# Four stacked graph layers on one core: folded product columns, two buffers per load, high parts first

### What does this kernel compute?

```python
# layer 0: attention over the edges
q, k, v = x @ Wq.T + bq, x @ Wk.T + bk, x @ Wv.T + bv
w = adj * exp(q @ k.T);  x = LN(x + (w / w.sum(2)) @ v)
# layer 1: additive attention, three hops
Xw = x @ Wv + bv; sj = Xw @ aw[:d]; si = Xw @ aw[d:]
T = adj * exp(leaky_relu(sj[None, :] + si[:, None] + ab, 0.2));  T = T / (T.sum(-1) + 1e-12)
x = LN(x + relu(sum over k of (T^k x) @ Wk[k] + bk[k]))
# layer 2: two hypergraph convolutions over H = (adj != 0), weights w = first row of adj
#   out = D^-1 H B^-1 H^T (x @ W.T) + b;  relu and a layer norm between them
x = LN(x + hconv(layer_norm(relu(hconv(x, W1, b1)), gamma, beta), W2, b2))
# layer 3: mean aggregation
x = LN(relu(concat([x, (adj @ x) / max(deg, 1e-6)]) @ W.T))  # plus the residual x
```

### Which lines change?

- The part of the scores that one bias contributes becomes a per-row number: a column of the value product (`v`, now 258 columns) gives one number for each row of the transposed scores, which ScalarE adds as the bias of the exponential; the four `row_rep` matmuls are gone. ScalarE's exponential becomes two instructions and gets a small one before it (`ccol`).
- Layer 1's two numbers become two more columns of the third hop's product (`y2`, 258 columns). `si` and `sj` are gone; `scol` copies and scales the columns, and two transposes (`siT`) spread one of them over the rows. `lk` becomes two instructions.
- Products are begun with the terms that need only the high part that comes late (`high_terms`), and ended with the rest (`low_terms`). The count of matmuls is not changed by this.
- `xT`, `x`, the three copies of `adj` and the output tile have two buffers, each with its own semaphore, and a load waits for the release of the tile two graphs back instead of one.
- The lists of all engines are rewritten; `uT` and `u2` go from the end of a tick to the start of the next, as does `ag`. Prologue loads and folds are reordered.

```diff
         def run(op, lag):
             m = k - lag
             if 0 <= m < B:
-                op(m % G, lambda ago=0: m + 1 - ago, lambda ago=0: 16 * (m + 1 - ago))
+                op(m % G, lambda ago=0: m + 1 - ago, lambda ago=0: 16 * ((m - ago) // 2 + 1))
...
-        wk_hi, wk_lo = sb("wk_hi", [P, DT, K, D], F32R), sb("wk_lo", [P, DT, K, D], F32R)
+        v_hi, v_lo = sb("v_hi", [P, DT, DY], F32R), sb("v_lo", [P, DT, DY], F32R)
...
-        row_rep = sb("row_rep", [P, DT, P], F32R)
...
-        sj_bc = sb("sj_bc", [P, D])
...
             def weights(done, *pairs):
                 with nc.allow_non_contiguous_dma(reason="weight vectors as columns, once"):
                     for dst, src in pairs:
...
             def load_xT(m):
-                sp.wait_ge(s["xT_lo"], m)
+                freed(sp, s["xT_lo"], m - 1)
                 load("xT", xT, ld_xT, m)
 
             def load_x(m):
-                sp.wait_ge(s["z0"], m)
+                freed(sp, s["z0"], m - 1)
                 load("x", x, ld_x, m)
 
             def load_A0(m):
-                sp.wait_ge(s["pT"], m)
-                sp.wait_ge(s["HTw"], m)
+                freed(sp, s["pT"], m - 1)
+                freed(sp, s["HTw"], m - 1)
...
 
-            for k in range(B + 5):
+            for k in range(B + 6):
                 reload(k, load_xT, 0)
+                turn(k, store, 6)
+                reload(k, load_A0, 0)
+                reload(k, load_x, 1)
                 reload(k, load_A3, 3)
-                turn(k, store, 5)
-                reload(k, load_A0, 0)
-                reload(k, load_x, 0)
                 reload(k, load_A1, 1)
-            sp.wait_ge(stored, 16 * B)
+            for q in range(2):
+                sp.wait_ge(stored[q], 16 * (B // 2))
 
         @block.gpsimd
...
             def tick(run, k):
                 run(xT_lo, 0)
+                run(aT_lo, 4)
+                run(rs1, 2)
+                run(rs2, 3)
+                run(x2_lo, 2)
+                run(yf_lo, 3)
                 run(u_lo, 2)
+                run(rs3, 3)
+                run(T, 1)
                 run(xb, 0)
-                run(aT_lo, 3)
-                run(T, 1)
-                run(rs3, 3)
                 run(T_lo, 1)
-                run(r_lo, 2)
-                run(w1_lo, 1)
-                run(rs4, 4)
                 run(pT, 0)
                 run(pT_lo, 0)
-                run(rs1, 1)
-                run(rs2, 2)
-                run(x2_lo, 1)
+                run(rs4, 4)
+                run(w1_lo, 1)
+                run(r_lo, 2)
                 run(rs0, 0)
...
             def eT(g, at, loaded):
                 act.wait_ge(s["sT_ps"], at())
-                act.activation(E0[:, :, :], bank(0, 1), ACT.Exp, bias=bqbk[:, 0:1]).then_inc(s["eT"], 1)
+                act.wait_ge(s["ccol"], at())
+                for j in range(NT):
+                    last = act.activation(E0[:, j, :], bank(0, 1)[:, j], ACT.Exp, bias=c_col(g)[:, j:j + 1])
+                last.then_inc(s["eT"], 1)
 
             def v_hi_step(g, at, loaded):
                 act.wait_ge(s["v_ps"], at())
-                high_part(Y0[:, 0, :, 0:D], bank(0, 0), "v_hi")
+                act.activation(c_col(g), ps[0][:, :, D], ACT.Identity, bias=bqbk[:, 0:1]).then_inc(s["ccol"], 1)
+                high_part(Y0[:, 0, :, 0:D], ps[0][:, :, 0:D], "v_hi")
 
             def pT_hi(g, at, loaded):
...
 
+            def zs(g, at, loaded):
+                act.wait_ge(s["siT_ps"], at())
+                for t in range(NT):
+                    last = act.activation(E1[:, t, :].rearrange("p (b n) -> p b n", b=2), ps[1][:, :, DY:DY + P],
+                                          ACT.Relu, bias=sj_col(g)[:, t:t + 1])
+                last.then_inc(s["zs"], 1)
+
             def y2_hi(g, at, loaded):
-                act.wait_ge(s["y2_ps"], at())
-                high_part(Y1[:, 0, :, 0:D], bank(1, 1), "y2_hi")
-
-            def zs(g, at, loaded):
-                act.wait_ge(s["si_ps"], at())
-                act.wait_ge(s["sjc"], at())
-                for t in range(NT):
-                    last = act.activation(E1[:, t, :], bank(1, 0)[:, 0], ACT.Relu, bias=sj_col(g)[:, t:t + 1])
-                last.then_inc(s["zs"], 1)
+                act.wait_ge(s["lk"], at())
+                high_part(Y1[:, 0, :, 0:D], ps[1][:, :, 0:D], "y2_hi")
...
             def tick(run, k):
                 run(xT_hi, 0)
-                run(outp, 5)
-                run(HTb_step, 1)
-                run(x2, 2)
-                run(x2_hi, 2)
-                run(ya_sb, 4)
-                run(G_hi_step, 1)
-                run(yf_hi, 3)
                 run(x1, 1)
                 if k == 1:
                     layer3_high()
+                run(ya_sb, 4)
                 run(wbc, 1)
                 run(x1T_hi, 1)
+                run(x2, 2)
+                run(x2_hi, 2)
+                run(yf_hi, 3)
+                if k == 0:
+                    act.wait_ge(p_done, 4)
+                run(v_hi_step, 0)
+                run(zs, 1)
                 run(u_hi, 2)
-                if k == 0:
-                    act.wait_ge(p_done, 2)
+                run(aT_hi, 3)
+                run(y2_hi, 1)
+                run(e1, 1)
                 run(t_hi, 0)
                 if k == 0:
                     layer1_high()
-                run(zs, 1)
-                run(y2_hi, 1)
-                run(aT_hi, 3)
-                run(e1, 1)
+                run(x3, 3)
                 run(r, 2)
                 run(T_hi, 1)
-                run(y1_sb, 1)
-                run(x3, 3)
-                run(r_hi, 2)
-                run(sq, 2)
-                run(x3T_hi, 3)
-                run(w1_hi_step, 1)
-                run(v_hi_step, 0)
+                run(eT, 0)
                 if k == 0:
                     layer2_high()
-                if k == 0:
-                    act.wait_ge(p_done, 4)
-                run(eT, 0)
+                run(y1_sb, 1)
+                run(x3T_hi, 3)
+                run(sq, 2)
+                run(pT_hi, 0)
+                run(r_hi, 2)
+                run(w1_hi_step, 1)
+                run(HTb_step, 0)
                 run(yb_hi, 3)
-                run(pT_hi, 0)
-
-            walk(B, tick, 6)
+                run(outp, 4)
+                run(G_hi_step, 0)
+
+            walk(B, tick, 5)
 
         @block.vector
         def _(dve):
...
-            def sj(g, at, loaded):
-                dve.wait_ge(s["x1"], at())
-                freed(dve, s["e1"], at(1))
-                for t in range(NT):
-                    last = dve.scalar_tensor_tensor(K1[:, t, :], X1[:, t, :], 1.0, sj_bc[:, :],
-                                                    ALU.mult, ALU.mult, accum_out=sjraw(g)[:, t:t + 1])
-                last.then_inc(s["sjr"], 1)
-                dve.wait_ge(s["sjr"], at())
-                for t in range(NT):
-                    dve.tensor_scalar(sj_col(g)[:, t:t + 1], sjraw(g)[:, t:t + 1], e_const[:, 0:1], None, ALU.add)
-                for t in range(NT):
-                    last = dve.tensor_scalar(sj_fifth(g)[:, t:t + 1], sjraw(g)[:, t:t + 1], e_const[:, 0:1], 0.2,
-                                             ALU.add, ALU.mult)
-                last.then_inc(s["sjc"], 1)
+            def scol(g, at, loaded):
+                dve.wait_ge(s["y2_ps"], at())
+                dve.tensor_copy(si_col(g), ps[1][:, :, D + 1])
+                dve.tensor_scalar(sj_col(g), ps[1][:, :, D], e_const[:, 0:1], None, ALU.add)
+                dve.tensor_scalar(sj_fifth(g), ps[1][:, :, D], e_const[:, 0:1], 0.2, ALU.add, ALU.mult)\
+                    .then_inc(s["sjc"], 1)
 
...
             def lk(g, at, loaded):
                 dve.wait_ge(s["zs"], at())
-                dve.scalar_tensor_tensor(K1[:, :, :], E1[:, :, :], 4.0,
-                                         bank(1, 0)[:, 0:1].to_broadcast([P, NT, N]), ALU.mult, ALU.add)\
-                    .then_inc(s["lk"], 1)
+                freed(dve, s["e1"], at(1))
+                for t in range(NT):
+                    last = dve.scalar_tensor_tensor(K1[:, t, :].rearrange("p (b n) -> p b n", b=2),
+                                                    E1[:, t, :].rearrange("p (b n) -> p b n", b=2), 4.0,
+                                                    ps[1][:, :, DY:DY + P], ALU.mult, ALU.add)
+                last.then_inc(s["lk"], 1)
 
             def y0_sb(g, at, loaded):
...
             def tick(run, k):
+                run(v_lo_step, 0)
+                run(u, 2)
+                run(z3, 3)
+                run(lk, 1)
+                run(stats3, 3)
+                run(y2_lo, 1)
                 run(HT_step, 0)
-                run(lk, 1)
-                run(y2_lo, 1)
                 run(t_lo, 0)
                 if k == 0:
-                    score_weights()
                     layer1_operands()
                     layer1_biases()
                     layer1_weights()
```

(213 more changed lines are left out.)

212 lines of the change are left out of this document (108 added, 104 removed).

### Where does the old version spend its time?

The page is one execution under the profiler, slowest core; times in us unless marked ns, Lnnn a source line. Parts: engine busy times, 40 slices in busy tenths (PEclk is TensorE's granted clock), DMA queues, the critical chain, the costliest instruction groups (busy, mean ns, idle before and its releaser), DMA issues.

```text
span 1037.4 us, 22601 instructions
## 1 busy us (share of the span) xinstructions
PE 976.7 (94%) x7996; PEld 964.5 (93%) x7996; DVE 844.6 (81%) x3096; ACT 705.9 (68%) x1382; POOL 686.4 (66%) x713
## 2 busy tenths in 40 slices
PE   5678999999999999999999999999999999999773
PEld 4678999999999999999999999999999999999763
DVE  6567788889888888898888888988888888888643
ACT  3346777777777777777777777777777777777532
POOL 2246677777777777777777777777777777777532
PEclk9789999999999999999999999999999999999987
DMA  7011111222111112221111122212111222111000
GB/s 226 23 42 42 42 38 46 62 62 62 52 57 57 42 42 62 62 62 52 59 54 42 42 62 62 63 52 62 52 42 42 62 62 63 52 51 32 21 21 20
DMA packets 59087, 55.85 MB, mean 54 GB/s; under 512 B 6368, under 2 KB 58592, under 8 KB 58976
## 3 DMA queue, kind: packets, MB, share of 16 engines
q1 hardware_dynamic: 58976, 54.42, 17.5%
HBM read 46.02 MB, written 8.39 MB: 52 GB/s over the span
## 4 chain that ended last, share of the span: by engine, by line
PE 88%; DVE 4%; ACT 2%; issue 2%; POOL 2%; SPq 1%; DMA 1%; ACTq 0%; POOLq 0%; DVEq 0%
PE ps L1003 75%; PE ps L1067 4%; PE ps L1010 3%; PE ps L1107 3%; PE ps L1064 1%; SPq L250 1%; PE ps L1179 1%; DVE K L821 1%; PE ps L1101 1%; DMA b_bc<-in_b 1%; POOL RB L324 1%; DVE sm L726 0%; PE ps L1016 0%; ACT X L431 0%; ACT RB L426 0%
## 5 line engine op out<-in xcount | busy, mean ns | idle before, releaser
L1003 PE MATMUL ps<-Y,RB 128*128 128x258 f32 x1152 | 157.6, 286 | 10.8 <-POOL RB L324 6.4
L1003 PEld LDWEIGHTS ps<-Y,RB 128*128 128x128 f32 x1152 | 145.2, 191 | 11.9 <-POOL RB L324 7.9
L1003 PE MATMUL ps<-wk_hi,RA 128*128 128x256 f32 x768 | 148.6, 282 | 1.4 <-DVE Y L741 1.4
L328 POOL TENSOR_TENSOR sm<-sm,minus_half 128x2 f32<-128x2 f32 x128 | 101.8, 796 | 49.6 <-DVE sm L737 49.6
L1003 PEld LDWEIGHTS ps<-wk_hi,RA 128*128 128x128 f32 x768 | 123.2, 189 | 1.8 <-DVE Y L741 1.8
L431 ACT ACTIVATE X<-Z,sm 128x256 f32<-128x256 f32 x192 | 104.8, 599 | 16.4 <-POOL sm L330 16.4
L1003 PE MATMUL ps<-w_hi,RA 128*128 128x256 f32 x512 | 104.0, 286 | 5.0 <-DVE RA L741 5.0
L1003 PE MATMUL ps<-wk_lo,RA 128*128 128x256 f32 x384 | 108.4, 282 | 0.0
L324 POOL TENSOR_TENSOR RB<-E,RB 128x512 fp32r<-128x512 f32 x64 | 83.1, 1299 | 32.1 <-ACT RB L426 32.1
L324 POOL TENSOR_TENSOR RL<-R,RH 128x1024 fp32r<-128x1024 f32 x32 | 76.5, 2391 | 39.5 <-ACT RH L426 39.4
L726 DVE BATCH_NORM_STATS2 sm<-Z 128x6 f32<-128x256 f32 x256 | 95.8, 416 | 2.3
(11 more groups left out here) (180 smaller groups left out, 3182.3 us busy)
## 6 DMA issues: line engine op xcount, KB each, us to landing
A<-in_adjT SPq DMA_DIRECT2D x96, 256.0 KB, 2.8
xT<-in_xT SPq DMA_DIRECT2D x32, 256.0 KB, 2.7
x<-in_x SPq DMA_DIRECT2D x32, 256.0 KB, 2.8
out_x<-O SPq DMA_DIRECT2D x32, 256.0 KB, 2.2
st_w<-in_W2T SPq DMA_DIRECT2D x1, 512.0 KB, 6.7
st_w<-in_W1T SPq DMA_DIRECT2D x1, 512.0 KB, 6.7
st_w<-in_W3T SPq DMA_DIRECT2D x1, 512.0 KB, 6.5
st_bk<-in_bk SPq DMA_DIRECT2D x1, 384.0 KB, 6.0
```

The costliest lines, as they stand in the source:

```text
L328: pool.tensor_tensor(rstd(l, g), veps(l, g), minus_half[:, :], ALU.pow).then_inc(s["rs" + l], 1)
L1003: last = pe.matmul(out, lhs(k, a), rhs(k, b), start=(k == 0 and m == 0), stop=(k == kt - 1 and m == 2))
```

### How long did it take before?

| quantity | value |
| --- | --- |
| time, median of 3 runs | 1041.38 us |
| the profiled execution | 1039.67 us |
| span in the profile | 1037.4 us |
| TensorE (PE) busy | 976.7 us, 94% of the span, 7996 matmuls |
| VectorE (DVE) busy | 844.6 us, 81% |
| ScalarE (ACT) busy | 705.9 us, 68% |
| GpSimd (POOL) busy | 686.4 us, 66% |
| TensorE's share of the chain that ended last | 88% |
| granted TensorE clock, mean | 0.98 |

### What was expected?

The prediction took TensorE alone to bound the steady stretch. From 1041.4 us it took 31 us of saved TensorE work, added 6 us for waits and took 8 us for the ends: 1008 us, between 994 and 1024.

### Faster or slower?

The kernel now needs 3.6% less time.

The changed kernel takes 1003.62 us (median of 4 runs, 1001.77 to 1003.78), beside 1040.65 us for the kernel before in the same comparison. The ratio is 0.9637, with a 95% interval of 0.9614 to 0.966: 37 us or 3.6% faster. The profiled execution has a span of 1001.6 us.

A forecast was written before the change was run, and what follows sets the result against it.

The forecast's parts named there:

- what the removed matmuls are worth on TensorE: TensorE, per graph: four `row_rep` matmuls 0.48 us and six of `si` 0.71 us go, two transposes add 0.22 us; net 0.97 us.
- The two further columns in 24 matmuls: TensorE's product matmuls: two more columns in 24 of them should cost almost nothing.
- in the steady stretch TensorE alone bounds the kernel: Steady stretch, 312 to 520 us: TensorE busy for all 208.00 us, VectorE next with 180.07 us (87%).
- The sum of 31 us: Steady stretch: TensorE's net gain of 0.97 us per graph, 31 us in 32, giving 1010 us by products.
- The two multiplies: VectorE: loses two 978 ns instructions per graph, gains small ones, and stays behind TensorE.
- the waits in the new lists: `h` waiting for `z3`, `y0` for `zs`, `lk`, `y2_hi`, `y2_lo`: allowed 0.2 us per graph, 6 us in all.
- the early start of the products: Filling and draining: high parts first, with the shorter prologue, should shorten the ends; 8 us allowed.
- the danger that the prediction priced at 1052 us: Loop of waits through VectorE and ScalarE around layer 1: 1.3 us per graph cancels the gain; chance of slower 0.05.

### Why the prediction of 1008 us was right, and its account of the steady stretch was not

**The main cause.** The kernel became 37 us faster (1040.65 to 1003.62 us) because the two folds into product columns took work off both of two bounds that lay close together. The first is a loop of waits through VectorE, 29.59 us per graph: `pv` on TensorE, VectorE's list from `z0` over `sj` to `z3`, then `h`, which overwrites the sums that `z3` reads, and what follows on TensorE up to the next `pv`. Two multiplies of 978 ns went from it. The second is TensorE's own work, about 29.46 us per graph by an estimate from its starts, of which ten matmuls went and two transposes came. With TensorE's ten matmuls alone taken out of the kernel before, it took 1038.7 us beside 1039.49 us: nothing. With VectorE's two multiplies taken out as well, still on the old lists, it took 1014.35 us: 25 us faster. With ten matmuls of zeros put back into the changed kernel it took 1040.61 us: all of the gain gone. The last 11 us, from 1014.35 to 1003.62 us, come with the new lists and the early start of the products, and nearly all of them lie at the ends: one graph takes 28.82 us instead of 28.85 us, 1 us in 32, and the filling and draining take 79.4 us of the span instead of 88.2 us, 9 us.

**Right: what the removed matmuls are worth on TensorE.** The prediction took 1.19 us for ten of them and 0.22 us for the transposes, 0.97 us net. Ten put back cost 1.21 us per graph (30.03 against 28.82 us). The two further columns in 24 matmuls cost almost nothing, as it said: matmuls of 258 columns follow each other every 0.120 us, those of 256 every 0.117 to 0.118 us, which is 0.05 to 0.07 us per graph and about 2 us in all.

**Wrong: "in the steady stretch TensorE alone bounds the kernel".** This step was read from 208.00 busy us of 208 and from VectorE's 87%. Both readings mislead. TensorE did wait: in each of 23 steady graphs `h` began 0.15 us after `z3` had ended on VectorE, and on average 0.13 us later than the matmul before it allowed, which the busy time doesn't show. And VectorE's idle time lay where it waited for TensorE inside the loop, so it was no slack. With TensorE's work cut and VectorE's kept, one graph still took 29.53 us instead of 29.59 us, and the profile now shows TensorE waiting 0.5 us for `z3` in every graph. The sum of 31 us was therefore right only because the same change also shortened the loop. The prediction named the two multiplies and let them count for nothing; they were the other half of the gain. That the time came out 4 us from the forecast is in so far luck.

**Half right: the waits in the new lists.** It allowed 0.2 us per graph, at `h` behind `z3` and at `y0` behind `y2_lo`. Neither is seen; `h` now begins 0.33 us after `z3`. A wait that the profile gives as 0.30 us stands before `z1`, which needs ScalarE's copy of `y1` (0.60 us) with only four transposes (0.44 us) between. Counted from start to start it is 0.45 us. The steady stretch gains 0.77 us per graph, the very sum of the prediction, but by other terms: the waits grew from 0.13 to 0.45 us, by 0.32 us where 0.2 us were allowed, and TensorE's work fell by about 1.09 us where 0.97 us were. No run shows where the further 0.12 us come from.

**Mis-sized: the early start of the products.** The prediction used it, with the shorter prologue, for the ends alone. The ends gave 11 us for the 8 us allowed (90.5 to 79.4 us). With every product of the changed kernel made to wait for its low parts again, they went back to 89.3 us, so most of that is the early start's. But that kernel took 1043.9 us in all, and one graph 29.82 us: a loop over ScalarE's list and GpSimd's low part (1.31 us) to `pv` then binds. On the old lists, with TensorE's work cut and `sj` kept, the early start took 1038.7 to 1017.36 us. So the danger that the prediction priced at 1052 us, a loop of waits longer than TensorE's work, was real: it was in the kernel before, through VectorE, and it is in the new lists, through ScalarE and GpSimd, as soon as the early start is gone.

**The loads.** Their early issue does nothing: with each load waiting for the graph before again the kernel took 1002.03 us. The prediction gave them nothing, and rightly.

**What stays open.** The new lists, the shorter prologue and the early start were not each tried by themselves for the last 11 us; nor was the second buffer of the output tile. `sj` was not taken off alone with TensorE's work kept. By the estimate above that could gain no more than 0.13 us per graph, 4 us, before TensorE's 29.46 us bind. The changed kernel with the matmuls put back has no `sj` and takes 1040.61 us, but its lists are the new ones.

### What carries over to other kernels?

A pipelined kernel has a bound for every loop of waits beside one for each engine, and a tuned one may stand on several at once. Before a saving on the busiest engine is counted in full, follow the order of the lists once around through the next engine: sum its stretch between two waits on the busiest one, and add that one's stretch between them. Look also at the start times where the loop enters the busiest engine, and not at its busy time alone: a gap between two starts that is longer than between their neighbours is a wait. If the sum comes near the time of one graph, shorten both, and see whether work can begin with the operand that is there first.

### What did the runs show that was not expected?

TensorE's busy time hides short waits. Its records are drawn about 0.28 us long and begin 0.119 us apart, so a gap of up to 0.16 us between two matmuls doesn't show as idle. The timeline of TensorE in the kernel before with ten matmuls less per graph shows it (L1003 is a product; the matmuls from RB are `h`, the one from wk_hi the last of `y2`):

```profile
520.24 0.28 PE L1003 MATMUL ps<-wk_hi,RA 128*128 128x256 f32 x1
520.99 0.47 PE L1003 MATMUL ps<-RB,w_hi 128*128 128x256 f32 x2 [0.47 <-DVE Z L919]
```

0.75 us pass from start to start, which is 0.63 us beyond a matmul's 0.119 us, and 0.47 us of it are called idle. At the same place of the kernel before, with all its matmuls, the wait is short enough to vanish:

```profile
520.57 0.28 PE L1003 MATMUL ps<-wk_hi,RA 128*128 128x256 f32 x1
520.84 0.47 PE L1003 MATMUL ps<-RB,w_hi 128*128 128x256 f32 x2
```

0.27 us from start to start are 0.15 us too many, and none is called idle. That is why TensorE's 208.00 of 208 us looked like a bound by itself. Over the stretch from 312 to 520 us TensorE is busy for 204.11 us, 98%, in the kernel with ten matmuls less:

```profile
312.00:520.00 208.00, 204.11 (x1692) 201.25 (x1691) 180.44 (x672) 152.94 (x303) 151.23 (x156) 1.00 0.18 55
```

Yet 0.97 us of 29.46 us of work had been taken away, which is 3.3%. The idle time shown is 0.55 us per graph, a little over half. The Trainium skill, page Perfetto Trace Analysis, section "Identifying the Most-Contended Engine", says that matmul busy time is not a good measure of how near a kernel is to its limit because pipelined matmuls look smaller in the trace, and recommends the achieved arithmetic rate and the share of the weight loads instead. The trace agrees that busy time is no good measure, though here the records are longer than the 0.119 us between two starts, and so hide waits. The weight loads' time fell from 206.78 us in the kernel before to 201.25 us of 208, by 2.7%, where TensorE's busy time fell by 1.9%: the page's measure is nearer to the 3.3% taken away, and still short of it. In the kernel before the weight loads' idle time is 1.22 of 208 us, which is 0.17 us per graph, near the 0.13 us of the wait before `h` that TensorE's busy time doesn't show at all.
